# An attention scan and top-2 mixture of experts on one core: scatters in runs of at most four, seven token tiles per step, and another order of the first steps

## The diff under test

The scatters are numbered through all groups. Each step from the third on issues seven tiles (14 scatters) in pieces of two, four and one tiles, where it was eight tiles in pieces of one, four, one and two; what is left over is issued after the last step. Inside a piece, before every second tile and at its start, GpSimd waits until the scatters issued so far have landed, so at most four are under way. At the beginning the first half group of x comes in two DMAs, with statistics on each as it lands; two of its four tiles are normalised by VectorE and two by ScalarE; the projection weights are transposed to other banks and split in another order, with kv first; TensorE makes 14 transposes of the identity at the start, and 14 instead of 12 behind the first transposes; the first `a` projection comes ahead of the second half's transposes.

```diff
@@ -28,7 +28,6 @@
 PREPARE = (5, 7)
 LN_EPS = 1e-5
 NORM_MIN = 1e-12
-SCATTER_SPLIT = 2
@@ -233,6 +232,12 @@
                 return wlo[:, SPARE[hc], :]
             return hlo[:, hc % 3, :]
+        def wq_bank(k, c):
+
+            return (bank[3], bank[4], bank[5], bank[6])[k + 2 * (c // 4)]
+
+        WQ_PARTS = [(k, a, b) for a, b in ((0, 4), (4, NCH)) for k in range(KD)]
+
         def up_gate(e, t, hc):
             return bank[2] if (HC * t + hc) % 2 == 0 or in_drain(e, t) else bank[6]
@@ -261,6 +266,8 @@
         emptied = sem("emptied")
         x2_stored = [sem(f"x2_stored{h}") for h in range(2)]
         records_loaded = [sem(f"records_loaded{t}") for t in range(FT)]
+        x_first = sem("x_first")
+        norm_first = sem("norm_first")
         wq_t = sem("wq_t")
         wq_hi = sem("wq_hi")
         wq_lo = sem("wq_lo")
@@ -439,7 +446,10 @@
                     sync.dma_start(x2_rows[t][2 * S:2 * S + 1, :].rearrange("o (p c) -> p (o c)", p=P),
                                    zero[:, :]).then_inc(emptied, 16)
-            load_x(Turn(0), 0)
+            for a, b, done in ((0, HT // 2, x_first), (HT // 2, HT, x_loaded[0])):
+                sync.dma_start(
+                    ring_half(Turn(0), 0)[:, a:b, :],
+                    x_in[0:1, a * P:b * P, :].rearrange("o (j p) c -> p (o j) c", p=P)).then_inc(done, 16)
             sync.dma_start(wraw, w_qkva.rearrange("(c p) d -> p c d", p=P)).then_inc(wq_loaded, 16)
             sync.dma_start(gamma[:, :], gamma_in.rearrange("(k p) -> p k", p=P),
                            allow_slow_non_contiguous=True).then_inc(consts_loaded, 16)
@@ -559,13 +569,21 @@
                 wait(pool, stats2, g, 2, h + 1)
                 pool.tensor_tensor(sc2[:, h, :], ve2[:, h, :], halves[:, 0, :], ALU.pow).then_inc(pow2, 1)
-            def scatter(g, a, b):
-
-                if a == 0:
-
-                    pool.wait_ge(emptied, 16 * 2 * FT)
-                    wait(pool, routed, g, 1, 1)
-                for t in range(a, b):
+            def landed(n):
+
+                g, t = divmod(n, TILES)
+                pool.wait_ge(scattered[t // HT][g % 2], SCATTERED * (g // 2) + 16 * 2 * (t % HT + 1))
+
+            def scatter(a, b):
+
+                for n in range(a, b):
+                    g, t = Turn(n // TILES), n % TILES
+                    if n == 0:
+                        pool.wait_ge(emptied, 16 * 2 * FT)
+                    elif (n - a) % 2 == 0:
+                        landed(n - 1)
+                    if t == 0:
+                        wait(pool, routed, g, 1, 1)
                     for k in range(2):
                         pool.indirect_dma_start(
                             slots[:, :], bass.IndirectOffsetOnAxis(sloti[:, g.parity, k, t:t + 1], 0),
@@ -587,33 +605,42 @@
                     pool.indirect_dma_start(rows2[:, p, j, :], None, x2_rows[t][:, :],
                                             bass.IndirectOffsetOnAxis(idx, 0)).then_inc(rows_loaded[p], 16)
+            FIRST, PER_STEP = 2, TILES - 1
+
             def step(i):
-                A, C, Dg, late = (live(i, n) for n in (1, -1, -2, -3))
+                A, C = (live(i, n) for n in (1, -1))
+                n = FIRST + PER_STEP * (i.value - 3)
                 if i.value == -2:
                     pool.wait_ge(consts_made, 1)
-                if late:
-                    scatter(i.plus(-3), SCATTER_SPLIT, SCATTER_SPLIT + 1)
+                if n > 0:
+                    scatter(n, n + 2)
                 if A:
                     powers1(i.plus(1))
                 if i.value == G - 1:
                     gather(0, 0)
                 if C:
                     powers2(i.plus(-1), 0)
-                if late:
-                    scatter(i.plus(-3), SCATTER_SPLIT + 1, TILES - 1)
+                if n > 0:
+                    scatter(n + 2, n + 6)
                 if C:
                     powers2(i.plus(-1), 1)
-                if late:
-                    scatter(i.plus(-3), TILES - 1, TILES)
-                if Dg:
-                    scatter(i.plus(-2), 0, SCATTER_SPLIT)
+                if n > 0:
+                    scatter(n + 6, n + 7)
+                elif i.value == 2:
+                    scatter(0, FIRST)
             pipeline(step)
+            left = FIRST + PER_STEP * (G - 3)
+            last_late = TILES * (G - 2)
+            landed(left - 1)
             gather(0, 1)
-            scatter(Turn(G - 3), SCATTER_SPLIT, TILES)
+            pool.wait_ge(rows_loaded[1], 16 * FJ)
+            scatter(left, last_late - 5)
             powers2(last_group, 0)
+            scatter(last_late - 5, last_late - 2)
             powers2(last_group, 1)
+            scatter(last_late - 2, last_late)
             for h in range(2):
                 pool.wait_ge(x1_stored[h], 16 * G)
@@ -625,7 +652,7 @@
                     elif not last:
                         gather(e + 1, t + 2 - FT)
                     if (e, t) == (0, 0):
-                        scatter(before_last, 0, TILES)
+                        scatter(TILES * (G - 2), TILES * (G - 1))
                     for j in range(FJ):
                         pool.wait_ge(y_read, FT * FJ * e + FJ * t + j + 1 + FJ)
@@ -636,7 +663,7 @@
                     pool.wait_ge(added, 16 * FJ * FT * e + 16 * FJ * (t + 1))
                     pool.sem_inc(rows_free, 1)
                     if (e, t) == (0, 0):
-                        scatter(last_group, 0, TILES)
+                        scatter(TILES * (G - 1), TILES * G)
             experts(pool, expert)
@@ -659,7 +686,7 @@
                     wait(act, fac1, g, 1, 2)
                 wait(act, t1, g, 2, h)
-                for j in range(HT):
+                for j in range(HT // 2 if (g.value, h) == (0, 0) else HT):
                     last = act.activation(xn[:, j, :], xslot(g, h, j), ACT.Identity,
                                           bias=nb1[:, g.parity, h, j:j + 1], scale=sc1[:, g.parity, h, j:j + 1])
                 last.then_inc(norm1, 1)
@@ -696,10 +723,9 @@
             def projection_weights():
                 act.wait_ge(wq_t, 1)
-                for k in range(KD):
-                    for a, b in ((0, 512), (512, NCH * P)):
-                        act.activation(wThi[:, k, a:b], bank[2 + 2 * k + a // 512][:, 0:b - a],
-                                       ACT.Copy).then_inc(wq_hi, 1)
+                for k, a, b in WQ_PARTS:
+                    act.activation(wThi[:, k, a * P:b * P], wq_bank(k, a)[:, 0:(b - a) * P],
+                                   ACT.Copy).then_inc(wq_hi, 1)
             def first_weights(hc):
@@ -850,7 +876,10 @@
             MIN_VAR = LN_EPS * NORM_MIN ** 2 / D
             def statistics1(g, h, a=0, b=HT):
-                wait(dve, x_loaded[h], g, 16, 16)
+                if (g.value, h, a) == (0, 0, 0):
+                    dve.wait_ge(x_first, 16)
+                else:
+                    wait(dve, x_loaded[h], g, 16, 16)
                 for j in range(a, b):
                     last = dve.bn_stats(st1[:, h, j, :], xslot(g, h, j))
                 if b == HT:
@@ -1048,13 +1077,19 @@
                     dve.tensor_scalar(row[:, :, TOK].bitcast(I32), tokid[:, :], float(g.value * S), None,
                                       ALU.add).then_inc(routed, 1)
-            def projection_weights():
-
-                for k in range(KD):
-                    for m, (a, b) in enumerate(((0, 512), (512, NCH * P))):
-                        dve.wait_ge(wq_hi, 2 * k + m + 1)
-                        dve.tensor_tensor(wTlo[:, k, a:b], bank[2 + 2 * k + m][:, 0:b - a],
-                                          wThi[:, k, a:b].bitcast(F32), ALU.subtract).then_inc(wq_lo, 1)
+            def normalise_first():
+
+                for j in range(HT // 2, HT):
+                    last = dve.tensor_scalar(xn[:, j, :], xslot(Turn(0), 0, j), sc1[:, 0, 0, j:j + 1],
+                                             nb1[:, 0, 0, j:j + 1], ALU.mult, ALU.add)
+                last.then_inc(norm_first, 1)
+
+            def projection_weights(n):
+
+                k, a, b = WQ_PARTS[n]
+                dve.wait_ge(wq_hi, n + 1)
+                dve.tensor_tensor(wTlo[:, k, a * P:b * P], wq_bank(k, a)[:, 0:(b - a) * P],
+                                  wThi[:, k, a * P:b * P].bitcast(F32), ALU.subtract).then_inc(wq_lo, 1)
             def gates(e, t):
@@ -1085,18 +1120,24 @@
             def first_steps():
-                statistics1(Turn(0), 0)
+                statistics1(Turn(0), 0, 0, HT // 2)
+                statistics1(Turn(0), 0, HT // 2, HT)
                 spread1(Turn(0), 0)
                 variance_first(0)
                 factors_first(0)
+                dve.wait_ge(fac1, 1)
+                normalise_first()
+                projection_weights(0)
                 statistics1(Turn(0), 1)
                 spread1(Turn(0), 1)
                 variance_first(1)
-                projection_weights()
-                factors_first(1)
```

(31 more changed lines are left out.)

## The computation

```python
# x: (8, 1024, 256) f32; two layers, each with a residual
x = x + attn(layernorm(x));  x = x + ffn(layernorm(x))

def attn(x):                                  # weights w_qkva (768, 256), gamma (256)
    h = x / max(norm(x), 1e-12) * sqrt(256) * gamma
    q, kv, a = split(einsum('bnd,ed->bne', h, w_qkva), 3)
    a = sigmoid(a)                            # y[n] = a[n] * y[n-1] + kv[n], along n
    return q * associative_scan(binary_operator, (a, kv), axis=1)

def ffn(x):                                   # in 8 groups of S = 1024 tokens, E = 8 experts
    logits = x @ router_w
    # top-2 gates of the softmax; in each group an expert takes at most C = 256 tokens,
    # in order of token, first choices before second ones
    expert_inputs = einsum('GSEC,GSM->EGCM', dispatch, x)
    hidden = gelu(expert_inputs @ w0) * (expert_inputs @ w1)     # H = 1368
    return einsum('EGCM,GSEC->GSM', hidden @ wo, combine)
```

## Baseline

| | |
|---|---|
| median of 3 runs | 1753.93 us (1751.19 to 1760.82) |
| the profiled execution | 1761.3 us, span 1759.5 us |
| busy: TensorE (PE), VectorE (DVE), ScalarE (ACT), GpSimd (POOL) | 1681.3, 867.3, 724.4, 503.7 us |
| chain that ended last, by engine | PE 87%, another core or an unknown queue 6%, DVE 3%, ACT 2% |
| scatters, line 570 | 128, mean 992 ns, busy 126.9 us |

### Profiler output for the unedited kernel

The page is one execution under the profiler, slowest core; times in us unless marked ns, Lnnn a source line. Parts: engine busy times, 40 slices in busy tenths (PEclk is TensorE's granted clock), DMA queues, the critical chain, the costliest instruction groups (busy, mean ns, idle before and its releaser), DMA issues.

```text
span 1759.5 us, 22844 instructions
## 1 busy us (share of the span) xinstructions
PE 1681.3 (96%) x8740; PEld 1450.3 (82%) x8740; DVE 867.3 (49%) x1825; ACT 724.4 (41%) x1327; POOL 503.7 (29%) x431
## 2 busy tenths in 40 slices
PE   7988978598999999999999999999999999999998
PEld 6877766487888888888888888888888888888887
DVE  7977554143554455445544464446444644464442
ACT  5755533233443344334433443335333533353332
POOL 1265553524222222222222222222222222222211
PEclk9989888799999999999999999999999999999999
DMA  6533221202421142113211331123111411151111
GB/s 159 170 112 99 75 68 34 46 4 38 105 40 25 25 96 49 25 25 87 58 25 25 78 67 25 25 61 84 25 22 35 108 22 22 25 120 25 22 12 15
DMA packets 124980, 96.21 MB, mean 55 GB/s; under 512 B 27144, under 2 KB 120776, under 8 KB 124872
## 3 DMA queue, kind: packets, MB, share of 16 engines
q1 hardware_dynamic: 96200, 60.66, 12.7%
q0 software_dynamic: 28672, 34.10, 12.0%
HBM read 60.11 MB, written 34.61 MB: 54 GB/s over the span
## 4 chain that ended last, share of the span: by engine, by line
PE 87%; another core or an unknown queue 6%; DVE 3%; ACT 2%; issue 1%; DMA 0%; POOL 0%; DVEq 0%; SPq 0%; ACTq 0%
PE bank L1530 26%; PE bank L1517 26%; PE bank L1546 16%; PE bank L1548 9%; PE bank L1343 4%; PE bank L1423 2%; PE bank L1391 1%; PE bank L1541 1%; PE bank L1543 1%; PE bank L1379 0%; DVE st L855 0%; ACT xn L663 0%; DVE y L898 0%; DMA xring<-in_L_attn_x 0%
## 5 line engine op out<-in xcount | busy, mean ns | idle before, releaser
L1282 DVE TENSOR_TENSOR y<-bank,sig 128x512 f32<-128x512 f32 (+1 forms) x352 | 243.2, 691 | 498.6 <-PE bank L1530 448.7
L633 POOL DMA_INDIRECT out<-xring,slot_records x128 | 214.3, 1674 | 910.6 <-DVE xring L1262 848.4
L1546 PE MATMUL bank<-wo,hhi 128*128 128x512 f32 (+1 forms) x1276 | 447.4, 388 | 0.0
L802 ACT ACTIVATE hhi<-y 128x512 fp32r<-128x512 f32 (+1 forms) x349 | 220.4, 631 | 534.3 <-DVE y L1282 506.4
L1548 PE MATMUL bank<-wo,hlo 128*128 128x256 f32 (+1 forms) x1396 | 382.3, 274 | 0.0
L1285 DVE TENSOR_TENSOR hlo<-y,hhi 128x512 fp32r<-128x512 f32 (+1 forms) x349 | 241.7, 692 | 243.5 <-ACT hhi L802 237.9
L792 ACT ACTIVATE sig<-bank 128x512 f32<-128x512 f32 (+1 forms) x352 | 209.0, 594 | 300.5 <-PE bank L1517 276.4
L1546 PEld LDWEIGHTS bank<-wo,hhi 128*128 128x128 f32 (+1 forms) x1276 | 239.2, 187 | 43.7 <-DVE hlo L1285 0.2
L1548 PEld LDWEIGHTS bank<-wo,hlo 128*128 128x128 f32 (+1 forms) x1396 | 262.0, 188 | 6.6
L1517 PE MATMUL bank<-xThi,whi 128*128 128x512 f32 x704 | 216.9, 389 | 20.4 <-ACT sig L792 14.0
L1530 PE MATMUL bank<-xThi,whi 128*128 128x512 f32 x704 | 213.5, 383 | 12.4 <-DVE y L1282 11.1
(11 more groups left out here) (133 smaller groups left out, 1601.5 us busy)
## 6 DMA issues: line engine op xcount, KB each, us to landing
stage<-in_L_ffn_w_kernel SPq DMA_DIRECT2D x160, 128.0 KB
stage<-in_L_ffn_wo_kernel SPq DMA_DIRECT2D x80, 128.0 KB
xring<-in_L_attn_x SPq DMA_DIRECT2D x16, 512.0 KB
out<-xring SPq DMA_DIRECT2D x16, 512.0 KB
x_rows<-rows SPq DMA_DIRECT2D x16, 512.0 KB
slots<-records,sloti POOLq DMA_INDIRECT x128
rows<-x_rows,slot_records POOLq DMA_INDIRECT x128
out<-xring,slot_records POOLq DMA_INDIRECT x128
```

What stands on the lines that cost most here:

```text
L633: pool.indirect_dma_start(out_rows, bass.IndirectOffsetOnAxis(idx, 0), ysb[:, t % 2, j, :], None, compute_op=ALU.add).then_inc(added, 16)
L802: act.activation(h_high(e, t, hc)[0:n, :], hf[0:n, hc % 2, :], ACT.Copy).then_inc(h_hi, 1)
L1282: dve.tensor_tensor(hf[0:n, hc % 2, :], up_value(e, t, hc)[0:n, :], gel[0:n, hc % 2, :], ALU.mult).then_inc(mul_done, 1)
L1546: pe.matmul(lines(yb[j][:, :]), high, lines(wo[0:n, hc, :, :].rearrange("p s c -> p (s c)")), start=hc == 0, stop=end, skip_group_check=True)
```

## A guess before measuring

TensorE, busy 1681.3 of 1759.5 us, was taken to set the end, with 94 us winnable between 95 and 435 us. Sum: 1753.9 - 56 (scatters) - 2 (beginning) = 1696 us, range 1670 to 1726.

## Timing with the edit

The edit saved 2.8% of the run time.

The changed kernel takes 1708.65 us (median of 4 runs, 1703.48 to 1710.42) where the kernel before took 1757.38 us beside it. The ratio is 0.9717, with a 95% interval from 0.9686 to 0.9748: 48.7 us, 2.8% faster.

What follows compares the result with a forecast made beforehand.

Steps and rivals of the forecast that it cites:

- The unknown waits as the thing to win: Between 95 and 435 us, TensorE's 60.8 us idle plus 33.5 us from low clock, together 94 us, can be won.
- The share of 60%: Part of the 94 us between 95 and 435 us expected to be won, 56 us; runs of four and gathers remain.
- What the waits are: Unknown waits, some 98 us of the chain, read as an engine's instruction supply held up behind a crowded DMA queue.
- "Mostly hidden" as the price: GpSimd, busy 93.7 of 165 us: some three landing waits per step, each about 1.7 us, mostly hidden.
- The beginning to win 2 us: Start of kernel: two tiles less of statistics and normalising behind the last load shorten the chain by about 2 us.
- The way to the other side: Landing up to 10.4 us makes GpSimd slowest, unknown waits stay; 3 us more in 6 steps, about 1770 us; slower 0.03.

## Review

### Why the prediction was right in its sum and wrong in three of its steps

The prediction was 1696 us, 58 us less than before; measured were 1708.65 us, 48.7 us less. The main cause of the gain is that GpSimd's scatters no longer come in long unbroken runs. With the waits between them taken out again, and all else as changed, the kernel took 1752.84 us (0.9985 of before); with the waits alone added to the kernel before it took 1715.32 us (0.9765); with all of the change 1708.65 us (0.9717).

**The unknown waits as the thing to win: right.** The prediction took the waits whose releaser the profile does not know, and the low clock behind them, as what could be won, 94 us of idle time and slowed work of TensorE between 95 and 435 us, and 60% of that, 56 us, as what would be. The time fell by 48.7 us. The share of 60% had no row behind it, so that it came out near is luck; what there was to win was read rightly. Over all engines these waits came to 141 us between 60 and 430 us before and to 30.8 us after. The waits for landing alone, added to the kernel before, left 42.2 us; where the gathers were kept apart from the scatters as well, 1.5 us were left. The clock follows: it was at its lower level for 81.9 us before and for 30.7 us after.

**What the waits are: not as predicted.** The prediction read them as an engine whose instructions are held up behind a crowded DMA queue. The trace before does not bear that out. It shows ScalarE waiting for 14.90 us until 342.36 us, and between 333 and 346 us no packet of an instruction queue moved, only the software queue's; the last instruction packet before had started at 331.00 us and taken 0.52 us, and the next came at 361.12 us:

```profile
342.36 0.60 ACT L792 ACTIVATE sig<-bank 128x512 f32<-128x512 f32 x1 [14.90 <-remote]
...
DMA packets 304, 0.05 MB, mean 4 GB/s; under 512 B 288, under 2 KB 304, under 8 KB 304
## 3 DMA queue, kind: packets, MB, share of 16 engines
q0 software_dynamic: 304, 0.05, 5.7%
```

Nor was the queue crowded. Counted from the packets of the kernel before, the last data packet of a scatter ended 1.7 us after the scatter's start (median, 4.5 us at most), inside the long runs too. When a scatter started, at most three earlier ones were still moving data, and in 114 of 128 cases at most one (121 of 128 after the change). So the bound of four under way, taken as a bound on the queue, changes next to nothing.

What these waits wait for is a signal of TensorE that comes late. The products that ScalarE waited for until 342.36 us are recorded as done at 327.67 us. Here is a second case from the kernel before, TensorE's transposes and some of what follows them, and ScalarE's copy that waits for these transposes:

```profile
197.85 1.03 PE L1354 MATMUL bank<-ident,xn 128*128 128x128 f32 x8
...
200.08 1.03 PE L1379 MATMUL bank<-ident,rows 128*128 128x128 f32 x8
...
203.31 0.62 PE L1343 MATMUL bank<-xThi,wTlo 128*128 128x512 f32 x2 [0.33 <-issue]
```

```profile
204.79 0.69 ACT L673 ACTIVATE xThi<-bank,gamma 128x512 fp32r<-128x512 f32 x1 [7.24 <-remote]
```

The transposes are recorded from 197.85 to 198.88 us, and the copy starts 5.9 us later, at 204.79 us, though it waits for nothing but them. GpSimd went on issuing in that time, and VectorE computed until 201.9 us. By the Trainium skill ("Perfetto Trace Analysis", "Summary: the profiler window per engine type"), the profiler only estimates the end of a TensorE instruction. So the records can't say whether TensorE itself stood still or only its signals were late, and by which path a run of indirect DMAs does this stays open. What is shown is the condition: the waits come with unbroken runs, of eight scatters (1728.22 us) or more (1752.84 us) and where gathers join the scatters, and a break of about 1.7 us that waits for no scatter to land (1712.84 us) helps as much as the wait, within the intervals.

**"Mostly hidden" as the price: wrong.** The prediction put some three waits of 1.7 us a step on GpSimd, off the path. The code has four a step, and between 60 and 200 us nine of them show as waits, 2.3 us each (20.9 us). But GpSimd runs its program in order, and the powers of the normalisations stand behind the scatters: VectorE came to wait 15.2 us for the powers and ScalarE 18.6 us for VectorE's factors (1.1 us before). GpSimd's scatters and their landing hold 30.5% of the chain there, which is 43 of 140 us, and held none of it before. One wait is replaced by another: up to the last scan of the eighth group, with which the steps over the groups end, 12.0 us were won, and from there to the first write of `part`, which stands behind the overlap of the last groups with the first expert (the drain), 39.7 us, although between 330 and 430 us too scatters and landing hold 19.5% of the chain. That GpSimd had become the limit is supported by the kernel with two more breaks around the gathers: it lost the unknown waits almost entirely and still took 1707.51 us, and between 200 and 330 us scatters and landing now hold 32.0% of its chain. How many of the missing microseconds are due to this was not measured by itself. By the Trainium skill ("DMA: Bandwidth & Descriptors", "Anatomy of one DMA — SWDGE (gpsimd) path") most of a DMA's fixed 2 us is the receipt of the last write. The trace after has about that total, but not that share: the last scatter of a run of four starts at 342.39 us and GpSimd goes on 2.35 us later; its first data packet starts 1.53 us after the scatter, its last packet ends at 1.7 us, and 0.65 us are left behind it. Here most of the time passes ahead of the data.

```profile
342.39 0.95 POOL L588 DMA_INDIRECT slots<-records,sloti  x1 [0.30 <-issue]
344.74 1.37 POOL L588 DMA_INDIRECT slots<-records,sloti  x1 [1.39 <-DMA slots<-records,sloti]
```

**The beginning to win 2 us: wrong in sign.** The prediction started from a load of x of 7.04 us and counted two tiles of statistics and normalising less behind it. That load is the one of the second half group, which the change does not split: it is issued at 2.41 us, and its statistics start at 9.47 us. The first half group, which is split, has its statistics 0.9 us sooner (3.76 instead of 4.68 us). But the prediction did not follow the weights. With one issue more ahead of it, the load of the projection weights is issued at 1.79 instead of 1.28 us and takes 7.5 instead of 5.6 us to land, and TensorE begins on the weights at 9.30 us where it was 7.01 us. They, and not x, are now what the first products wait for. The 14 transposes at the start end at 6.47 us and TensorE then idles for 2.84 us; the 12 transposes of the weights behind them take 2.60 us, and took 2.79 us without them. Before, then after:

```profile
2.41 0.67 SPq L402 DMA_DIRECT2D xring<-in_L_attn_x  x1
...
4.68 1.40 DVE L855 BATCH_NORM_STATS2 st<-xring 128x6 f32<-128x256 f32 x4 [4.68 <-DMA xring<-in_L_attn_x]
...
7.01 2.79 PE L1410 MATMUL bank<-ident,rows 128*128 128x128 f32 x12 [7.01 <-DMA rows<-in_L_attn_w_qkva]
...
9.47 1.41 DVE L855 BATCH_NORM_STATS2 st<-xring 128x6 f32<-128x256 f32 x4 [1.37 <-DMA xring<-in_L_attn_x]
```

```profile
3.38 3.09 PE L1455 MATMUL bank<-ident 128*128 128x128 f32 x14 [3.38 <-POOL expert_no L555]
...
3.76 1.45 DVE L884 BATCH_NORM_STATS2 st<-xring 128x6 f32<-128x256 f32 x4 [3.76 <-DMA xring<-in_L_attn_x]
...
9.30 2.60 PE L1461 MATMUL bank<-ident,rows 128*128 128x128 f32 x12 [2.84 <-DMA rows<-in_L_attn_w_qkva]
```

The first router products come 3.3 us later. That the new beginning is later is no accident of one trace: the last scan of the first group starts at 34.1 to 35.9 us in the five traces with the new beginning and at 32.1 to 32.2 us in the three with the old one. How much of it is due to the weights is open. Their load differs from trace to trace: with the same beginning TensorE began on them at 6.74 to 9.55 us. In the trace with 6.74 us, sooner than before, that scan still came 1.9 us late, with a granted clock of 0.96 between 15 and 62 us. Why the load itself takes longer, and what the new order of the first steps costs, was not isolated. In the time the late start doesn't show: with the old beginning put back the kernel took 1709.24 us, 0.9733 of before [0.9711, 0.9754], with the new one 1708.65 us, 0.9717 [0.9686, 0.9748]. From the fourth group on GpSimd's scatters set the pace, and of the 3.3 us only 1.0 us are left at 118 us and none at 397 us.

**The way to the other side: its mechanism came, its size didn't.** The prediction's rival was that GpSimd becomes the slowest engine, the unknown waits stay and each step grows by 3 us. GpSimd's scatters did come onto the chain (43 of 140 us), but the unknown waits did not stay, so the steps with scatters took 28 to 35 us from last scan to last scan (32 to 40 us before) instead of growing.

### What to carry to other kernels

A scatter of 128 records cost GpSimd 1.27 us here, and in a long unbroken run the scatters cost other engines more: look for waits without a known releaser that stand inside such a run, and try a break in the run first; a blind one of about 1.7 us was enough here. The break is not free, since GpSimd's other work stands behind it; put what other engines wait for ahead of the scatters, and judge a shortened wait by what then leads the chain. Behind a load split in two the work on the next load began 2.3 us later here (0.3 us sooner to 2.5 us later in four other traces), so follow each consumer's load and not only the one that was split.

### What the runs showed of the hardware

- Unbroken runs of indirect DMAs of GpSimd held up what other engines wait for from TensorE by up to 14.90 us, and the granted clock stood at 0.5, its level of 1.2 GHz, afterwards, 81.9 us in all. Over all engines such waits came to 141 us between 60 and 430 us before. Runs of at most four left 30.8 us, with the gathers kept apart 1.5 us, runs of up to eight 110 us, unbounded ones in the changed kernel 125.7 us.
- The break mattered and not the wait for landing: a computation of about 1.7 us on GpSimd between the runs (1712.84 us) served as well as the wait for landing (1708.65 us), as far as the overlapping intervals tell. Nor did the number of scatters under way matter: even in the unbroken runs of the kernel before it was at most three when the next one started.
- A scatter of 128 records held GpSimd for 0.96 us, with 0.30 us of issue. In the drain the wait for its landing ended 1.39 us after that (342.39 to 344.74 us in all); between 60 and 200 us nine waits for landing took 2.3 us on average and up to 4.1 us.
